# The gate's tangent moved from the stored gate blocks to the loaded rows, through PSUM, in a four-layer graph network kernel

### What is the reference?

```python
h = relu(layernorm(x)); x = x + relu(gat_conv(relu(gcn_conv(h))))      # layer 0
h = relu(layernorm(x))                                                 # layer 1
gate = sigmoid(silu(rbf @ W1 + b1) @ W2 + b2)      # rbf: 50000 x 64; W1: 64 x 256; W2: 256 x 256
msg  = gate * h[src]
aggr = segment_sum(msg, dst)
x = x + h + silu(concatenate([h, aggr]) @ U1 + c1) @ U2 + c2
# layer 2: messages relu(concat(h[dst], h[src]) @ W_msg + b), summed, updated, normalised
# layer 3: attention with 8 heads, normalised
```

### What does the change do?

The early and late blocks are stored after the bias add, without the tangent. In the gate stage ScalarE applies the tangent to the loaded gates, two steps (128x512) at a time, into PSUM banks 2 and 7, and VectorE's product reads its gate from there. One-hots are made three quarters ahead, not four. The first layer's two halves lie in one bank each (1 and 6), and each half of its weights is padded with zeros to 128 rows. One more wait, of the first loads on the memset of the padding, comes with it.

```diff
-        w_rbf = sb("w_rbf", [2 * RBF, D])
+        w_rbf = sb("w_rbf", [2 * RBF, 2, D])
-        HID_BANKS = (PS[:, 1:3, 0:D], PS[:, 6:8, 0:D])
+        HID_BANKS = tuple(PS[:, i, :].rearrange("p (r c) -> p r c", r=2) for i in (1, 6))
+        TANH_BANKS = (2, 7)
@@ gate_store
-                sp.wait_ge(gate("gate"), 4 * m + 2 * b + 2)
+                sp.wait_ge(gate("biased"), 4 * m + 2 * b + 2)
@@ GpSimd, start
+            pool.memset(w_rbf[:, :, :], 0.0).then_inc(pads_set, 1)
@@ ScalarE, early blocks
-                    gate_tanh(it, b, 0, early_space)
...
-                    gate_tanh(it, b, 1, early_space)
@@ ScalarE, gate stage
+            def slot_gates(it, q, reused=True):
+                act.wait_ge(gate(f"gates{q}"), 64 * it + 64)
+                for a in range(2):
+                    if reused:
+                        act.wait_ge(gate("gated"), ROUND * it + 4 * q + 2 * a - 2)
+                    k = 4 * q + 2 * a
+                    nc.scalar.activation(banks[TANH_BANKS[a]].rearrange("p (k d) -> p k d", k=2), gate_in[:, k:k + 2, :],
+                                         ACT.Tanh, scale=0.5).then_inc(gate("tanh"), 1)
-            for q in range(4):
+            for q in range(3):
                 four_onehots(q, q, False)
+            slot_gates(0, 0, False)
...
                     if not last_block:
                         gate_cols(n + 1, 1 - b, late_space)
-                    gate_tanh(EARLY // 2 + it, b, 0, late_space)
-                    four_onehots(4 * it + 4 + 2 * b, 2 * b, True)
+                    slot_gates(it, 2 * b + 1)
+                    four_onehots(4 * it + 3 + 2 * b, (3 + 2 * b) % 4, not (first_round and b == 0))
                     if not last_block:
                         for h in range(2):
                             gate_silu(n + 1, 1 - b, h, late_space)
-                    gate_tanh(EARLY // 2 + it, b, 1, late_space)
-                    four_onehots(4 * it + 5 + 2 * b, 2 * b + 1, True)
+                    slot_gates(it + b, 2 * b + 2 - 4 * b)
+                    four_onehots(4 * it + 4 + 2 * b, 2 * b, True)
@@ ScalarE, last rounds
+                slot_gates((j - 2) // 4, (j - 2) % 4)
                 four_onehots(j, j % 4, True)
@@ TensorE, first layer
                 for r in range(2):
-                    half = slice(r * RBF, (r + 1) * RBF)
-                    nc.tensor.matmul(HID_BANKS[h][:, r, :], w_rbf[half, h * P:(h + 1) * P], space.cols[b][half, :],
+                    nc.tensor.matmul(HID_BANKS[h][:, r, :], w_rbf[:, r, h * P:(h + 1) * P], space.cols[b],
@@ VectorE, gate stage
-                    dve.wait_ge(gate(f"gates{q}"), 64 * (it + 1))
                     for k in range(4):
                         r = G[:, 4 * q + k, 0:D]
-                        nc.vector.scalar_tensor_tensor(out=r, in0=gate_in[:, 4 * q + k, :], scalar=1.0, in1=r,
+                        if k % 2 == 0:
+                            dve.wait_ge(gate("tanh"), 8 * it + 2 * q + k // 2 + 1)
+                        gates = banks[TANH_BANKS[k // 2]][:, k % 2 * D:(k % 2 + 1) * D]
+                        nc.vector.scalar_tensor_tensor(out=r, in0=gates, scalar=1.0, in1=r,
                                                        op0=ALU.add, op1=ALU.mult).then_inc(gate("gated"), 1)
```

More of the change, by code:

```diff
@@ L447, in _ @@
                 sp.dma_start(lasts_i[:, :], dst[0:E].rearrange("(o r e) -> o r e", o=1, e=LONG)[:, :, LONG - 1]).then_inc(lasts_in, 16)
-            sp.wait_ge(pads_set, 4)
+            sp.wait_ge(pads_set, 5)
             whole = (E // P // EQR) * EQR * P
@@ L505, in _ @@
             for i in range(2):
-                sp.dma_start(w_rbf[i * RBF:(i + 1) * RBF, :], e_w1).then_inc(rest, 16)
+                sp.dma_start(w_rbf[i * RBF:(i + 1) * RBF, i, :], e_w1).then_inc(rest, 16)
             sp.dma_start(w_gate[:, :, :], blocks(e_w2)).then_inc(rest, 16)
@@ L918, in gate_silu @@
                                      bias=b_rbf[:, h:h + 1]).then_inc(gate("hid"), 1)
[L920 to L925, removed]
             act.wait_ge(prep("rest_in"), REST)
@@ L990, in _, with late_round @@
                 gate_silu(EARLY, 0, h, late_space)
-            def late_round(it, last_blocks):
+            def late_round(it, first_round, last_blocks):
                 for b in range(2):
@@ L1002, in late_round @@
                             gate_silu(n + 1, 1 - b, h, late_space)
-                    gate_tanh(EARLY // 2 + it, b, 1, late_space)
-                    four_onehots(4 * it + 5 + 2 * b, 2 * b + 1, True)
-            with act.Fori(0, LATE_ROUNDS - 1) as it:
-                late_round(it, False)
-            late_round(LATE_ROUNDS - 1, True)
+                    slot_gates(it + b, 2 * b + 2 - 4 * b)
+                    four_onehots(4 * it + 4 + 2 * b, 2 * b, True)
+            late_round(0, True, False)
+            with act.Fori(1, LATE_ROUNDS - 1) as it:
+                late_round(it, False, False)
+            late_round(LATE_ROUNDS - 1, False, True)
             def own_hidden_in(it):
@@ L1014, in own_hidden_in @@
                         act.wait_ge(*n3.at("own_mm", 4 * it + 4))
-                    nc.scalar.activation(HT[:, 2 * it:2 * it + 2, h, :], banks[6 + h][:, 0:2 * P].rearrange("p (k n) -> p k n", k=2),
+                    nc.scalar.activation(HT[:, 2 * it:2 * it + 2, h, :], banks[1 + 5 * h][:, 0:2 * P].rearrange("p (k n) -> p k n", k=2),
                                          ACT.Copy).then_inc(n3("own_in"), 1)
             evacuated = 0
-            for j in range(4 * LATE_ROUNDS + 4, STEPS // 4):
+            for j in range(4 * LATE_ROUNDS + 3, STEPS // 4):
+                slot_gates((j - 2) // 4, (j - 2) % 4)
                 four_onehots(j, j % 4, True)
-                while evacuated < PAIRS and 16 * LATE_ROUNDS + 3 * evacuated + 2 <= 4 * j - 9:
+                while evacuated < PAIRS and 16 * LATE_ROUNDS + 3 * evacuated + 2 <= 4 * j - 11:
                     own_hidden_in(evacuated)
                     evacuated += 1
+            for q in range(2, 4):
+                slot_gates(ROUNDS - 1, q)
             for it in range(evacuated, PAIRS):
@@ L1406, in own_hidden @@
                     for c in range(2):
-                        nc.tensor.matmul(banks[6 + h][:, 0:2 * P], w_a[:, c, h * P:(h + 1) * P], HT[:, 2 * it:2 * it + 2, c, :],
+                        nc.tensor.matmul(banks[1 + 5 * h][:, 0:2 * P], w_a[:, c, h * P:(h + 1) * P], HT[:, 2 * it:2 * it + 2, c, :],
                                          start=c == 0, stop=c == 1).then_inc(n3("own_mm"), 1)
```

### Where does the old version spend its time?

How to read it: one execution, slowest core, us unless ns; L and a number is a source line. 1 busy time by engine, 2 the same in 40 slices (tenths; PEclk the granted TensorE clock), 3 DMA queues, 4 the chain that set the end, 5 groups by cost and what they waited for, 6 DMA issues and landing times. The chain is left out here.

```text
span 3252.8 us, 53675 instructions
## 1 busy us (share of the span) xinstructions
PE 2406.0 (74%) x10212; PEld 1689.4 (52%) x10213; DVE 2220.7 (68%) x6595; ACT 1425.8 (44%) x2917; POOL 2174.3 (67%) x2266
## 2 busy tenths in 40 slices
PE   4799999836655663888888898888887637777761
PEld 3566666624443442666666676666665424444440
DVE  6666666546666677666666546777777558888888
ACT  4222222213333335566656455444444446555551
POOL 4677777467777764777777317777774277777755
PEclk9899999967878785999999999999999867776775
DMA  5555555544444452888888514444443144444441
GB/s 149 181 172 172 172 169 169 120 121 128 125 125 127 128 120 77 270 260 262 262 259 261 109 60 131 129 128 127 129 129 57 59 129 136 131 137 131 133 74 39
DMA packets 241356, 471.44 MB, mean 145 GB/s; under 512 B 51099, under 2 KB 151239, under 8 KB 241212
## 3 DMA queue, kind: packets, MB, share of 16 engines
q0 software_dynamic: 101248, 278.25, 32.0%
q1 hardware_dynamic: 139964, 191.78, 17.5%
HBM read 397.35 MB, written 72.48 MB: 144 GB/s over the span
## 5 line engine op out<-in xcount | busy, mean ns | idle before, releaser
L1722 DVE TENSOR_TENSOR acc<-acc,psum 128x256 f32 (+2 forms) x2080 | 875.5, 421 | 392.7 <-PE psum L1201 262.4
L1201 PE MATMUL psum<-G,onehot 128*128 128x256 f32 x2496 | 773.5, 405 | 149.1 <-DVE acc L1722 124.0
L1201 PEld LDWEIGHTS psum<-G,onehot 128*128 128x128 f32 x2496 | 429.5, 191 | 382.0 <-DVE acc L1722 281.3
L712 POOL DMA_INDIRECT G<-table_msg,srcI x416 | 395.7, 951 | 172.0 <-issue 88.6
L712 POOL DMA_INDIRECT G<-table_gcn,srcI x416 | 394.4, 948 | 166.0 <-issue 102.0
L712 POOL DMA_INDIRECT G<-table_gate,srcI x416 | 407.2, 979 | 146.4 <-issue 90.1
L1498 PE MATMUL psum<-Q,H 128*128 x832 | 215.3, 405 | 32.7 <-ACT H L1077 32.6
L924 ACT ACTIVATE HT<-HT 128x512 f32<-128x512 f32 x104 | 65.5, 630 | 369.4 <-DVE HT L1731 369.4
L1097 ACT ACTIVATE G<-G 128x1024 f32<-128x1024 f32 x104 | 109.9, 1057 | 268.0 <-DVE G L2209 268.0
L1233 PE MATMUL psum<-w_gate,HT 128*128 128x256 f32 x832 | 219.1, 386 | 0.0
L1355 PE MATMUL psum<-G,onehot 128*128 128x258 f32 (+1 forms) x576 | 211.5, 508 | 5.9 <-DVE acc L1722 2.4
(11 more groups left out here) (326 smaller groups left out, 4961.2 us busy)
## 6 DMA issues: line engine op xcount, KB each, us to landing
H<-gate_rows SPq DMA_DIRECT2D x416, 128.0 KB
gate_rows<-HT SPq DMA_DIRECT2D x52, 512.0 KB, 3.3
HT<-dloc_rows SPq DMA_DIRECT2D x52, 512.0 KB, 4.1
gate_rows<-Q SPq DMA_DIRECT2D x46, 512.0 KB, 3.6
H<-dloc_rows SPq DMA_DIRECT2D x26, 512.0 KB, 4.1
HT<-in_edge_attr SPq DMA_DIRECT2D x52, 128.0 KB
G<-table_gcn,srcI POOLq DMA_INDIRECT x416
G<-table_gate,srcI POOLq DMA_INDIRECT x416
```

The costliest lines, as they stand in the source:

```text
L712: pool.indirect_dma_start(out=places[b][:, k, 0:width], out_offset=None, in_=table, in_offset=bass.IndirectOffsetOnAxis(ap=srcI[:, step:st ...
L1201: nc.tensor.matmul(banks[4 + k % 2][:, 0:D], onehot[:, k, :], G[:, k, 0:D], start=True, stop=True).then_inc(ph("mm"), 1)
L1722: nc.vector.tensor_tensor(acc[:, bass.ds(reg, 1), 0:width], acc[:, bass.ds(reg, 1), 0:width], banks[sums_in[k % len(sums_in)]][:, 0:width] ...
```

### How long did it take before?

| what | value |
|---|---|
| median of 3 runs | 3253.94 us (3251.57 to 3256.26) |
| the profiled execution, its own time | 3254.81 us |
| its span | 3252.8 us, mean granted clock 0.874 |
| busy over the span | PE 74%, DVE 68%, POOL 67%, ACT 44% |
| 100 to 640 us (GCN stage): PE, DVE, ACT, POOL busy | 504.91, 336.88, 145.83, 388.81 of 540 us; clock 0.98 |
| 1300 to 1750 us (gate stage): the same | 390.61, 303.21, 272.38, 336.58 of 450 us; clock 1.00 |
| DVE product of the gate stage (L2145) | x416, 423 ns each, from 1299.5 to 1841.5 us |
| DVE add of a step (L1722) | x2080, 421 ns each |

### Faster or slower?

Slower: a run takes 2.7% more time than it did.

The changed kernel takes 3341.76 us (median of 4 runs, 3339.3 to 3345.2) against 3254.36 us (4 runs, 3251.57 to 3256.26). The ratio is 1.0268, 95% interval 1.0252 to 1.0284: 87.4 us slower. The profiled execution took 3339.64 us with a span of 3337.6 us and a mean granted clock of 0.879.

The account below looks back on a forecast made before the run. No engine was full in the gate stage; PE-DVE handovers paced it. Delays of 0.9 and 1.0 us plus 0.2 for padding made 2.1 us for each of 46 blocks, 97 us: 3350 us forecast, between 3305 and 3385.

Parts of the forecast that it names:

- The first step: Gate stage: total work binds no engine; PE and DVE pass steps to and fro, one 8-step half round taking 10.5 us.
- A lower clock: Whole kernel: a lower granted clock, as PE idles more, could lengthen the time; no size given.
- the two delays: Gate stage: DVE's product waits for tangents that ACT's order puts behind PE; with padding 2.1 us per block, 97 us over 46.
- The first, scatter 2: Gate stage: tangent of steps 4 and 5 follows gate_cols, which waits for transposes; scatter 2 comes 0.9 us later.
- The second, scatter 6: Gate stage: tangent of steps 8 and 9 follows both SiLUs, the second awaiting the first-layer product; scatter 6 comes 1.0 us later.
- Padding: Gate stage, first layer: four full passes in place of 0.70 us add perhaps 0.2 us per block.
- the last rounds, without blocks, have no such waits: End of the gate stage: the three last rounds have no waits of ACT's tangents for PE, so no loss was put there.
- the GCN stage keeps its pace: GCN stage: should hardly move, paced by a gather each 1.245 us (241 in 300 us), with tangents off the path.
- The way to a faster kernel: Gate stage: if ACT's order is hidden and padding frees PE's gaps, 10.0 us a block, saving 24 us: 3230 us; faster 0.07.

### Why was the prediction right: ACT's order?

Main cause: with the change DVE's product needs a tangent from ScalarE, and ScalarE's fixed program order put the tangents of both quarters of each block (8 steps, two quarters of four) behind instructions that wait for TensorE: those of steps 4 to 7 behind gate_cols, ScalarE's copy of the transposed columns out of PSUM, and those of the next four behind the second SiLU. Scatter k below is TensorE's one-hot matmul of step k of the block. With only these two orders altered, and all the new work kept, the kernel took 3268.2 us instead of 3341.8, a ratio to the kernel before of 1.0032 instead of 1.0268. So about 1.0268 - 1.0032 = 0.0236, or 77 us of the 87, is lost only in that order.

- The first step was that no engine is full in the gate stage, and that the pace came from the handing to and fro of PE and DVE. It held: from 1300 to 1750 us PE, DVE and POOL were less busy with the change, ACT hardly more (275.86 us after 272.38), and the granted clock was 0.99 after 1.00, at its upper level. A lower clock, given as a risk, didn't come.
- The steps that were mis-sized are the two delays. The first, scatter 2 behind transposes, gate_cols, tangent, product and add, was put at 0.9 us; from the end of the transposes to scatter 2's matmul it measured 0.60 (1.75 us after 1.15). The second, scatter 6 behind the first layer, the second SiLU, tangent, product and add, was put at 1.0 us; from the end of the first layer to scatter 6 it measured 0.73 (2.06 after 1.33). The sums added whole durations, but ScalarE and DVE start an instruction before the record of the last one ends. From start to start, gate_cols to tangent took 0.28 us where 0.36 was put in, SiLU to tangent 0.59 for 0.67, product to add 0.34 for 0.42. The tangent into PSUM took 0.59 us; 0.65 was put in, where the row of the kernel before said 0.63.
- Left out were 0.10 us each in the intervals behind scatters 2 and 6: the two matmuls of a scatter that has waited take 0.70 us, 0.59 where the weight load ran ahead. In all the block rose from 10.54 to 12.30 us, by 1.76 where 2.1 was forecast, and the 46 blocks gave 78.5 us, not 97.
- Padding was given a cost of 0.2 us a block as part of the second delay. The trace of the changed kernel agrees: the first layer ended 1.56 us behind scatter 4's start, 1.33 before, so 0.23 us more stands ahead of the second SiLU; an estimate for 46 blocks is 46 x 0.23 = 10.6 us. No run took the padding out of the changed kernel. Put alone on the kernel before, where no product waits behind that SiLU, it cost 0.13% of the kernel's time (0.03 to 0.23%), and 0.7 us over the 46 late blocks of the profiled executions. The pauses of 0.33 us in PE's weight loads on either side of the 64-row matmuls, which the trace of before shows, were gone. The Trainium skill (TensorEngine Tiling (Array Packing), Key Properties) says that a change of tiling mode drains TensorE; the pauses between 64-row and 128-row work, and their absence with one mode, agree.
- Outside the steady blocks the forecast had nothing. The entry of the stage cost 3.3 us, as the first late block's first layer stood behind the tangents that waited for gate rows from HBM; with the order turned there it fell from 19.6 to 16.9 us. That the last rounds, without blocks, have no such waits was wrong: they cost 6.8 us. From the last second-layer gate product to the last add of the stage the time rose from 59.7 to 66.5 us, and behind that add it stayed the same (102.2 and 102.1). In those rounds PE's products for the nodes' own rows wait 6.0 us for ACT's copies of them where they waited 1.3, and DVE's adds wait 26.8 us for PE where they waited 16.7 (in 62 us after and 55 us before). ACT has these copies behind tangents, which there wait 9.0 us for DVE. The change also moved these products to other banks and their copies to another place between the one-hots; no run tells these causes apart.
- That the GCN stage keeps its pace held: 241 gathers in 300 us before and after, though its tangents are gone.
- The way to a faster kernel, the gather's pace of 10.0 us a block, didn't open even with both orders altered: the block then takes 10.71 us, against 10.5 before. The scatter behind DVE's bias add still has its 1.4 us of waiting there, as before.

The forecast of 3350 us lies 8 us above the 3341.8 measured, and that it lies so near is in part luck: the blocks were put 18.5 us too high, and 10.1 us of entry and last rounds, which it left out, made up for over half of it. The order at the heart of it agrees with the Trainium skill (PSUM — Partial Sum Buffer, Engine vs sequencer instructions), by which ScalarE's queue is strictly first in, first out: a tangent whose gates and bank are ready doesn't pass a gate_cols that waits, and 113.4 us of such waits (57.4 and 56.0) stand in 300 us of ScalarE's idle time.

What stays open: some 11 us (0.23 to 0.42%) remain with both orders altered. In the profiled executions they lie in the blocks (8.1 us), the entry (3.3) and the last rounds (6.8), together 18.2 us in the stage; these two executions lie 17 us apart, more than the medians do. In the blocks the first product of steps 4 to 7 then starts not behind its tangent but 0.12 us behind a load of registers by DVE's own sequencer, which takes 0.85 to 0.91 us on average there and took 0.34 before. Why this load became longer wasn't settled.

### What carries over to other kernels?

When work that nobody waited for is put on the path (here a tangent that only a store had needed), look first not at its busy time but at what stands ahead of it in its engine's program and waits for others: an engine that is 61% busy can set the pace. Add up such a chain from start to start, not from whole durations: here 2.00 and 2.31 us were put in for chains that took 1.75 and 2.06 us. A small cost, like the padding's 0.23 us, counts only where something waits behind it. Issue instructions in the order in which their results are needed, and move the ones with late inputs and late readers, like the SiLUs here, behind those with early inputs and early readers.

### What did the runs show of the hardware?

The long ones among the gather's instructions on GpSimd were gone where DVE's product reads its gate from PSUM instead of SBUF. The page's groups of before and after, in this order:

```profile
L712 POOL DMA_INDIRECT G<-table_gate,srcI x416 | 407.2, 979 | 146.4 <-issue 90.1
```

```profile
L714 POOL DMA_INDIRECT G<-table_gate,srcI x416 | 393.0, 945 | 245.8 <-PE psum L1209 204.4
```

The mean fell from 979 to 945 ns and the longest from 1196 to 964 ns, while the median hardly moved (946 and 944): 89 of the 416 took longer than 964 ns before, none after. It is so also with both orders altered, where the pace is nearly that of before (mean 945, longest 964), while with the padding alone the mean stayed at 980 and the longest at 1205. The Trainium skill (SBUF — State Buffer, SBUF: two separate sides) says that a DVE instruction with two SBUF inputs can hold the port pair that it shares with GpSimd against a GpSimd instruction that reads SBUF; the rows fit this, but no run here took the port by itself, and the message stage, whose product reads only one input from SBUF in both kernels, also has 29 and 27 such long gathers of 416. It bought no time: GpSimd waited 204.4 us for PE in that stage.

The tangent of 128x512 took 630 ns in SBUF and 593 ns from SBUF into PSUM. The Trainium skill (ScalarE: Activation LUTs, Step-by-step: what each stage is for) says that ScalarE reaches PSUM faster than SBUF; the trace agrees, by 37 ns. The product took 423 ns with its gate in SBUF and 419 ns with its gate in PSUM, so no price for reading PSUM shows.

A load of four target numbers by DVE's sequencer took 340 to 352 ns in the gate stage before, and up to 991 ns with both orders altered, though its code is the same; where it was long it set the start of DVE's next product.
